# A gated unit over 25 node tiles, done in groups of five

**Trace summary.** One profiled execution on the slowest core, in us unless ns is written; L12 is line 12 of the kernel. 1 busy time (PEld: TensorE's weight loads), 2 busy tenths in 40 slices (PEclk: granted clock), 3 DMA queues, 4 the chain that ended last, 5 costly groups with the idle time before them and its releaser, 6 DMA issues. The chain is left out here.

```text
span 1370.4 us, 33357 instructions
## 1 busy us (share of the span) xinstructions
PE 1040.4 (76%) x9008; PEld 720.6 (53%) x9008; DVE 1124.0 (82%) x5345; ACT 834.2 (61%) x2576; POOL 894.3 (65%) x914
## 2 busy tenths in 40 slices
PE   1227577575777989899858989888988898889853
PEld 0101001010036988797736767677766776768642
DVE  8979799797975767665538897999899989897967
ACT  5367577575732000012328797989888979797933
POOL 5757777576677776657027777777777777777610
PEclk9855555555556999999857796989798979795955
DMA  8000000000010000003365555555555555554301
GB/s 310 0 18 22 18 22 18 14 21 17 19 27 19 19 19 21 18 15 89 99 200 142 142 150 135 152 145 149 142 146 144 148 140 151 139 152 134 102 1 23
DMA packets 102737, 117.92 MB, mean 86 GB/s; under 512 B 28289, under 2 KB 86556, under 8 KB 102428
## 3 DMA queue, kind: packets, MB, share of 16 engines
q0 software_dynamic: 35584, 56.95, 16.1%
q1 hardware_dynamic: 65180, 50.51, 13.3%
q10 hardware_dynamic: 1792, 8.36, 1.5%
HBM read 91.69 MB, written 24.04 MB: 84 GB/s over the span
## 5 line engine op out<-in xcount | busy, mean ns | idle before, releaser
L1021 POOL DMA_INDIRECT row_ring<-target_rows,rec_ring x464 | 443.1, 955 | 199.6 <-issue 124.1
L437 POOL DMA_INDIRECT edge_records<-record_ring,row_i x416 | 403.5, 970 | 188.1 <-issue 122.6
L354 PE MATMUL ps_counts<-dst_hot,src_hot 128*128 128x500 bf16 x416 | 205.0, 597 | 139.4 <-issue 97.0
L354 PEld LDWEIGHTS ps_counts<-dst_hot,src_hot 128*128 128x128 bf16 x416 | 28.6, 105 | 315.3 <-ACT src_hot L491 188.3
L1089 ACT ACTIVATE turn<-ps_turn 128x512 bf16<-128x512 bf16 x232 | 138.0, 595 | 71.7 <-PE ps_turn L1036 69.2
L744 DVE TENSOR_SCALAR dst_hot<-iota_cols,column_in_window 128x500 bf16<-128x500 f16 x416 | 149.5, 400 | 34.3 <-issue 34.3
L1070 PE MATMUL ps_sum<-row_ring,edge_weight 128*128 128x65 f32 x928 | 175.7, 320 | 1.7 <-DVE sum_slots L1171 1.4
L1097 ACT ACTIVATE by_src<-neg,score 128x128 f32<-128x128 bf16 x464 | 159.9, 393 | 24.6 <-DVE hidden_relu L1162 21.4
L1045 PE MATMUL ps_hid<-parts_of_pair,turn 128*128 128x145 bf16 x1392 | 171.0, 255 | 0.8 <-DVE hidden_sum L1145 0.8
L1083 ACT ACTIVATE edge_weight<-by_src,shift 128x128 f32<-128x128 f32 x464 | 157.7, 387 | 3.3 <-DVE shift L1178 3.3
L1145 DVE TENSOR_TENSOR hidden_sum<-ps_hid,row_ring 128x290 f32<-128x290 f32 x232 | 105.3, 454 | 56.6 <-PE ps_hid L1047 37.8
(11 more groups left out here) (248 smaller groups left out, 2217.8 us busy)
## 6 DMA issues: line engine op xcount, KB each, us to landing
parts_of_pair<-source_rows SPq DMA_DIRECT2D x232, 108.8 KB
edge_records<-pad_records ACTq DMA_DIRECT2D x8, 986.0 KB, 12.7
rec_ring<-edge_records SPq DMA_DIRECT2D x58, 136.0 KB
row_ring<-target_rows,rec_ring POOLq DMA_INDIRECT x464
edge_records<-record_ring,row_i POOLq DMA_INDIRECT x416, 2.2
attr_ring<-in_attr SPq DMA_DIRECT2D x26, 112.0 KB
source_rows<-adjacency SPq DMA_DIRECT2D x25, 108.8 KB, 2.2
target_rows<-adjacency SPq DMA_DIRECT2D x25, 104.5 KB, 2.1
```

The source lines that it names most:

```text
L354: last = nc.tensor.matmul(ps_c[s][:], src_hot[:, s, j, :], dst_hot[:, s, j, :], start=(j == 0), stop=(j == 1))
L437: pool.indirect_dma_start(table[:, :], bass.IndirectOffsetOnAxis(ap=row_i[:, t:t + 1], axis=0), ring[:, j % SLOTS, k, :], None).then_inc(s ...
L1021: pool.indirect_dma_start(rows[:, t, :], None, qtable[:, :], bass.IndirectOffsetOnAxis(ap=rec[:, t, 0:1].bitcast(I32), axis=0)).then_inc(g ...
```

**Old kernel.**

| | us |
|---|---|
| median of three runs | 1370.34 |
| the profiled execution's own time | 1372.21 |
| its span | 1370.4 |
| last sum of the edge attention copied | 1315.8 |
| first instruction of `gru` | 1316.3 |
| first message tile copied by ScalarE | 1322.5 |
| first of the last sums (L1299) | 1352.3 |
| last of the last sums ends (L1304) | 1367.5 |

**Reference program.**

```python
gh = msg @ W_hh.T + b_hh
i_r, i_z, i_n = jnp.split(gi, 3, axis=1)
h_r, h_z, h_n = jnp.split(gh, 3, axis=1)
r = sigmoid(i_r + h_r)
z = sigmoid(i_z + h_z)
n = tanh(i_n + r * h_n)
new_h = (1.0 - z) * n + z * msg
h_out = where(deg > 0, new_h, h)      # the kernel's result is x + h_out
```

**Patch.** Messages are made by groups of five tiles and turned straight from `msg` (64 columns wide, no padded tile), three and then two to a PSUM buffer, with one ScalarE copy for each. The products of a group go to one PSUM region, two of them to a bank; gate sums, both Tanhs and the steps between work on five tiles at once, and the n part is read where it lies in PSUM. The last sums of group g-1 stand between the gate sums and the pre-n steps of group g. The addition of x and h is moved from GpSimd to VectorE, the setting of the row of ones from VectorE to GpSimd. Loops are written out.

```diff
-    tile, m_t = sb("msg_tile", [P, 2, P]), sb("msg_turned", [D + 1, 2, P])
+    m_t = sb("msg_turned", [D + 1, 2, G, P])
-    ps_t = [ctx.enter_context(nc.psum_tensor(f"ps_mt{k}", [P, P], F32)) for k in range(2)]
-    ps_g = [ctx.enter_context(nc.psum_tensor(f"ps_gates{k}", [P, 3 * D], F32)) for k in range(2)]
+    ps_t = [ctx.enter_context(nc.psum_tensor(f"ps_mt{k}", [P, 4, P], F32)) for k in range(2)]
+    ps_g = [ctx.enter_context(nc.psum_tensor(f"ps_gates{k}", [P, 6, 4 * D], F32)) for k in range(2)]
...
         def _(pool):
-            nc.gpsimd.memset(tile[:], 0.0).then_inc(zeroed, 1)
-            nc.gpsimd.tensor_tensor(xh[:], x[:], h[:], ALU.add).then_inc(added, 1)
+            nc.gpsimd.memset(m_t[D:D + 1, :, :, :], 1.0).then_inc(ones_set, 1)
...
+        def _(pe):
+            def turn(g):
+                pe.wait_ge(begun, g + 1)
+                for k, (a, b) in enumerate(HALVES):          # HALVES = ((0, 3), (3, 5))
+                    if g >= 1:
+                        pe.wait_ge(turned_c, 2 * (g - 1) + k + 1)
+                    for j in range(a, b):
+                        last = nc.tensor.transpose(ps_t[k][0:D, j - a, :], msg[:, g * G + j, :], keep["ident"][:])
+                    last.then_inc(turned, 1)
+
+            turn(0)
+            pe.wait_ge(ones_set, 1)
+            for g in range(GROUPS):
+                if g + 1 < GROUPS:
+                    turn(g + 1)
+                if g >= 2:
+                    pe.wait_ge(pre_n, g - 1)
+                for k, (a, b) in enumerate(HALVES):
+                    pe.wait_ge(turned_c, 2 * g + k + 1)
+                    for j in range(a, b):
+                        last = nc.tensor.matmul(ps_g[g % 2][:, j, 0:3 * D], m_t[:, g % 2, j, :], w_hh[:], start=True, stop=True)
+                last.then_inc(made, 1)
...
+            def turned_back(g):
+                for k, (a, b) in enumerate(HALVES):
+                    act.wait_ge(turned, 2 * g + k + 1)
+                    if g >= 2 and k == 0:
+                        act.wait_ge(made, g - 1)
+                    nc.scalar.activation(m_t[0:D, g % 2, a:b, :], ps_t[k][0:D, 0:b - a, :], ACT.Copy).then_inc(turned_c, 1)
+
+            turned_back(0)
+            for g in range(GROUPS):
+                if g + 1 < GROUPS:
+                    turned_back(g + 1)
+                act.wait_ge(summed, g + 1)
+                nc.scalar.activation(rz[:, of(g), :], rz[:, of(g), :], ACT.Tanh, scale=0.5).then_inc(gated, 1)
+                act.wait_ge(pre_n, g + 1)
+                nc.scalar.activation(nn[:, of(g), :], nn[:, of(g), :], ACT.Tanh).then_inc(n_done, 1)
...
+            def message(g):
+                nc.vector.tensor_tensor(msg[:, of(g), :], acc[:, of(g), 1:D + 1], den[:, of(g)].unsqueeze(2).to_broadcast([P, G, D]),
+                                        ALU.mult).then_inc(begun, 1)
+            # finish(g): the six last sums of group g, as before
...
+            message(0)
+            nc.vector.tensor_scalar(has[:], acc[:, :, 0], 0.5, None, ALU.is_ge)
+            message(1)
+            ch.link(nc.vector.tensor_tensor(xh[:], x[:], h[:], ALU.add))
             for g in range(GROUPS):
+                ps = ps_g[g % 2]
+                v.wait_ge(made, g + 1)
+                nc.vector.tensor_tensor(rz[:, of(g), :], gi[:, of(g), 0:2 * D], ps[:, 0:G, 0:2 * D], ALU.add).then_inc(summed, 1)
+                if g + 2 < GROUPS:
+                    message(g + 2)
+                if g >= 1:
+                    finish(g - 1)
+                v.wait_ge(gated, g + 1)
+                t = t1[:, of(g), :]
+                ch.link(nc.vector.scalar_tensor_tensor(t, rz[:, of(g), 0:D], 1.0, ps[:, 0:G, 2 * D:3 * D], ALU.add, ALU.mult))
+                nc.vector.scalar_tensor_tensor(nn[:, of(g), :], t, 0.5, gi[:, of(g), 2 * D:3 * D], ALU.mult, ALU.add).then_inc(pre_n, 1)
+            finish(GROUPS - 1)
```

More of the change, by code:

```diff
@@ L1204, in gru, with of @@
     GROUPS = NB // G
-    msg, gh = sb("message", [P, NB, D]), sb("n_of_msg", [P, NB, D])
+    HALVES = ((0, 3), (3, G))
+    msg = sb("message", [P, NB, D])
     den, has = sb("den", [P, NB]), sb("has_edge", [P, NB])
-    tile, m_t = sb("msg_tile", [P, 2, P]), sb("msg_turned", [D + 1, 2, P])
+    m_t = sb("msg_turned", [D + 1, 2, G, P])
     rz, nn, t1 = sb("rz", [P, NB, 2 * D]), sb("nn", [P, NB, D]), sb("gru_t1", [P, NB, D])
     xh = sb("x_plus_h", [P, NB, D])
-    ps_t = [ctx.enter_context(nc.psum_tensor(f"ps_mt{k}", [P, P], F32)) for k in range(2)]
-    ps_g = [ctx.enter_context(nc.psum_tensor(f"ps_gates{k}", [P, 3 * D], F32)) for k in range(2)]
[L1212 to L1215, removed]
-    x = keep["x"]
[L1218 to L1224, removed]
+    ps_t = [ctx.enter_context(nc.psum_tensor(f"ps_mt{k}", [P, 4, P], F32)) for k in range(2)]
+    ps_g = [ctx.enter_context(nc.psum_tensor(f"ps_gates{k}", [P, 6, 4 * D], F32)) for k in range(2)]
+    (ones_set, begun, vsteps, turned, turned_c, made, summed, gated, pre_n, n_done, finished, stored) = (
+        sem(x) for x in ("gru_ones", "msg_ready", "gru_vsteps", "gru_turned", "gru_turned_c", "gru_made", "gru_summed",
+                         "gru_gated", "gru_pre_n", "gru_n", "gru_finished", "out_stored"))
+    x = keep["x"]
+    def of(g):
+        return slice(g * G, (g + 1) * G)
     with nc.Block() as block:
@@ L1228, in _ @@
         def _(pool):
-            nc.gpsimd.memset(tile[:], 0.0).then_inc(zeroed, 1)
-            nc.gpsimd.tensor_tensor(xh[:], x[:], h[:], ALU.add).then_inc(added, 1)
+            nc.gpsimd.memset(m_t[D:D + 1, :, :, :], 1.0).then_inc(ones_set, 1)
+        @block.tensor
+        def _(pe):
[19 more added lines that the diff above has]
+                last.then_inc(made, 1)
@@ L1270, in _, with finish @@
             ch = Chain(v, vsteps)
-            nc.vector.memset(m_t[D:D + 1, :, :], 1.0).then_inc(zeroed, 1)
-            nc.vector.tensor_scalar(has[:], acc[:, :, 0], 0.5, None, ALU.is_ge)
+            def message(g):
+                nc.vector.tensor_tensor(msg[:, of(g), :], acc[:, of(g), 1:D + 1], den[:, of(g)].unsqueeze(2).to_broadcast([P, G, D]),
+                                        ALU.mult).then_inc(begun, 1)
+            def finish(g):
+                z, t, n = rz[:, of(g), D:2 * D], t1[:, of(g), :], nn[:, of(g), :]
+                v.wait_ge(n_done, g + 1)
+                ch.link(nc.vector.tensor_tensor(t, msg[:, of(g), :], n, ALU.subtract))
+                ch.link(nc.vector.scalar_tensor_tensor(t, z, 1.0, t, ALU.add, ALU.mult))
+                ch.link(nc.vector.scalar_tensor_tensor(t, t, 0.5, n, ALU.mult, ALU.add))
+                ch.link(nc.vector.tensor_tensor(t, t, h[:, of(g), :], ALU.subtract))
+                ch.link(nc.vector.tensor_tensor(t, t, has[:, of(g)].unsqueeze(2).to_broadcast([P, G, D]), ALU.mult))
+                nc.vector.tensor_tensor(xh[:, of(g), :], xh[:, of(g), :], t, ALU.add).then_inc(finished, 1)
@@ L1273, in _ @@
             ch.link(nc.vector.tensor_scalar(den[:], acc[:, :, 0], 0.5, None, ALU.max))
             ch.link(nc.vector.reciprocal(den[:], den[:]))
[L1275 to L1291, removed]
@@ L1292, in _ @@
-            run_steps(v, NB, 4, 4, one, head=8)
-            v.wait_ge(added, 1)
-            for g in range(GROUPS):
[L1296 to L1304, removed]
+            message(0)
@@ L1308, in _ @@
             ov = out.rearrange("(t p) d -> p t d", p=BN)
-            with sp.Fori(0, GROUPS) as g:
-                gs = bass.ds(g * G, G)
+            for g in range(GROUPS):
                 sp.wait_ge(finished, g + 1)
                 for a, b in node_parts():
-                    sp.dma_start(ov[a:b, gs, :], xh[a:b, gs, :]).then_inc(stored, 16)
+                    sp.dma_start(ov[a:b, of(g), :], xh[a:b, of(g), :]).then_inc(stored, 16)
             sp.wait_ge(stored, 2 * 16 * GROUPS)
```

**Effect.** Change in run time: -1.0%.

The changed kernel took 1355.66 us (median of 5 runs, 1354.11 to 1356.80) against 1368.01 for the kernel before (5 runs, 1366.08 to 1372.56). The ratio is 0.9896, with a 95% interval of 0.9883 to 0.9910: 12.35 us, or 1.0%, faster.

What follows compares the result with a forecast made beforehand. TensorE's ring was to set the pace, then VectorE: first products at 7.0 us, three periods to 25, last sums to 38.8, store to 41.7. Against 54 us that saves 12.3, giving 1358 us, range 1353 to 1363.5.

Steps and rivals of the forecast that it cites:

- the rings: Middle of the unit: three periods of some 6.0 us a group, from first products at 7.0 us to 25.
- VectorE's tail: End of the unit: VectorE finishes the third to fifth groups' work, last sums ending at 38.8 us, store at 41.7.
- The unit's new length: The last 54 us of the kernel, the only part changed, were to take 41.7 us, saving 12.3.
- First products at 7.0 us: Start of the unit: message 1.0 us, turns and copies 2.6, products 3.3.
- the first message: Start of the unit, ahead of the first turns: VectorE makes the first group's message, put at 1.0 us.
- TensorE's ring sets the pace: Group steps: TensorE works 4.3 us, then idles about 1.4 for a message behind gate sums; some 6.0 a period.
- VectorE takes over in the fourth and fifth group: After the fourth products at 25 us: VectorE is still in earlier work, fifth gate sums at 30.9, last sums to 38.8.
- the fifth products: Fifth group on TensorE: no turn ahead of them, so they end at 28.3 us, after the third period's 25.
- The 25 steps before: Old kernel's steps, 29.8 us: TensorE busy 15.02 of 16.1 us, a tile 0.21 for its turn and 0.64 for products.
- Addition of x and h free on VectorE: Start of the unit: the addition, 1.83 us on VectorE, falls in its wait for the first products.
- TensorE's clock has little to lose: TensorE in the unit: its clock was already 0.50 in steadier work, so it has little to lose.
- Slower only if the groups ran in series: Whole unit without overlap: 11.7 us a group, 65 us in all, 1381 us; chance of slower 0.02.

**Why the prediction was right.**

The main cause of the measured outcome is overlap, not grouping. The six last sums of each group, 3.1 us on VectorE, had stood behind all steps; now three of the five sets run while TensorE works on a later group. With them put back at the end, and all else as changed, the kernel took 1363.87 us against 1355.66, and the unit, from its first instruction to the end of the program, 49.2 us against 41.4. The second part is the addition of x and h: with it back on GpSimd the kernel took 1359.37 us and the unit 44.5, because VectorE's first message took 3.56 us beside GpSimd's addition in place of 0.49. With both put back, so that the work in groups, in written-out loops, is all that is left, the kernel took 1366.44 us, a ratio of 0.9978 (0.9962 to 0.9994) to the kernel before, and the unit 52.4 us against 54.1. Of the 12.7 us, then, 7.8 are the overlap of the last sums, 3.0 the addition and 1.7 the rest (together 12.5; 0.2 stays unassigned). Of the 1.7, 1.3 come from an earlier first turn: it waits for one group's message, not for all 25 tiles' and a padded copy.

Part of the closeness of the forecast is luck: errors of 1.1 us at the start, 0.6 in the rings and 0.8 in VectorE's tail cancel to 0.3. The mechanism, last sums in VectorE's idle time and a ring through TensorE and the message, was as forecast.

The steps of the prediction in turn:

- *The unit's new length, 41.7 us, a saving of 12.3.* It measured 41.4 us, and 12.35 us between the medians. The predicted time was 1358 us and the measured one 1355.66. The miss of 2.3 us is the base: the sum was taken from the profiled span of before, 1370.4, while the kernel before had a median of 1368.01 in the runs beside the changed one.
- *First products at 7.0 us.* They came at 8.1 us (1320.51 - 1312.38). The term that was too small is the first message, given 1.0 us and made after 2.1: the first VectorE instruction, den, alone took 1.15 us, for as long as GpSimd was setting 1280 ones in one partition (1.16 us), where in the kernel before it had taken 0.17. The prediction has no term for that work on GpSimd.
- *TensorE's ring sets the pace, 6.0 us a group, since the turns wait for a message made behind the gate sums.* The prediction's own terms, 4.3 of TensorE and 1.4 of idle, make 5.7; nothing in it accounts for the step to 6.0. The ring measured 5.79 us: 0.82 for gate sums, 0.41 to the message's end, 1.28 for turns, 3.21 for products, and handovers. With the messages made ahead of the loop the kernel took 1353.12 us and the unit 38.55 us, and the gate sums came 4.2 to 5.6 us apart. This wait was rightly named as the limit; that kernel's time alone would not show it, since its ratio of 0.9890 to the kernel before (0.9858 to 0.9922) holds the changed kernel's 0.9896. The 0.2 us too much in each of three rings, and 1.1 too little at the start, cancel to half a microsecond.
- *VectorE takes over in the fourth and fifth group.* Gate sums of the fifth group were to end at 30.9 us and ended at 31.1 (1343.46 - 1312.38); they began right behind VectorE's previous instruction, with no idle time noted. The durations of VectorE's wide instructions, worked out from 1600 columns in 1.83 us and 320 in 0.48, were right to 0.02 us (640 columns took 0.82). From the fourth products to the end the forecast was 16.7 us and the measurement 15.9 (1337.93 to 1353.8): most of its steps were put up to 0.2 us too long, and the fifth products, 4.0 us where 3.3 were forecast, cost nothing, since VectorE was not yet free for them.
- *The 25 steps before, described by TensorE's rows: 0.85 us a tile, about 1.1 with its gaps.* TensorE set the pace for the first six tiles, and again for the last. For the 16 between, in a rolled loop, gate sums came 1.21 us apart, and the chain that ended last ran through VectorE and its register instructions. The forecast is not hurt, as it took the 29.8 us of these steps from the trace; but 16 tiles at 1.21 in place of 0.85 are some 5.8 us, an estimate, that lay in the loop and not on TensorE. The kernel before with its loop written out and nothing else changed was not run.
- *Addition of x and h free on VectorE.* It took 1.82 us there, and VectorE still idled 3.90 us before the first gate sums.
- *TensorE's clock has little to lose.* It was 0.50 of full speed in every stretch of the unit, before and after, though TensorE now rests 1.3 us in each ring.
- *Slower only if the groups ran in series.* They did not: TensorE turned and multiplied the next group while VectorE was in the last sums of an earlier one.

**What to carry to other kernels.**

Look for the stretch in which one engine works alone at the end, and for the idle time that the same engine has earlier: moving 3.1 us of last sums into idle stretches of 3.15 us was worth 7.8 us in all. Batching five tiles into one instruction left the steps as long as they were (29.2 us against 29.5): the pace became a little faster (1.16 us a tile against 1.21 in the rolled loop), but the first results came later (6.1 us behind the first turn against 1.9), and a new wait came in. Before batching, ask what the present pace is made of: a high busy share of one engine didn't mean here that it set the pace, and the chain showed it. When work is batched, ask what the next batch's first input waits for: here it stood behind the gate sums and cost 1.3 us a group, and making it earlier took 2.9 us off the unit in the traced execution. Work that is handed to GpSimd is not free when VectorE has short instructions on the path beside it: here it cost 3.0 us.

**What the runs showed of the hardware that was not expected.**

- A GpSimd instruction on one single partition seems to hold VectorE as well. In all five traced kernels in which GpSimd sets the row of ones, den (25 columns) took 1.15 us beside that setting of 1280 values in one partition (1.16 us), and both ended within 0.05 us of each other. In the kernel before, where den began as GpSimd's work ended, it took 0.17 us. This is what the Trainium skill's page "SBUF — State Buffer", section "Who interferes with whom", says of tensor_scalar where it runs in its two-port mode; that den was in that mode no trace shows, and as den is also VectorE's first instruction of the unit in all five, a cost of being first is not ruled out. With the addition on GpSimd, VectorE's reciprocal, begun 0.01 us before it, took its usual 0.32 us; the message behind it was held.
- The program ahead of the unit is the same in all six kernels, yet its length varied by 6.4 us in the profiled executions: the unit began at 1309.87 us at the earliest and at 1316.32 at the latest. The mean granted clock of the whole execution went with it in these six: 0.758 in the earliest, 0.748 in the latest. In the other runs it didn't always: of six with the addition on GpSimd, the longest, 1362.94 us, had 0.758. The 6.4 us are half the gain measured here, so single executions of this kernel compare badly by their span. Parts of the unit repeat far better (the ring is 5.79 or 5.80 us in all four traces that have it), though how much the unit's whole length varies was not measured.
